# Output projection of cross attention: one 128-wide matmul in place of four 32-wide strips, and an earlier place among the steps

## The diff under test

Each piece of the projection is one matmul on all 128 columns instead of four on strips of 32. The pieces of a chunk may also start at the first idle step behind the step of its last head group, where they started at the first idle step behind the one after. For chunks 0 and 1 this is the same step (74 and 142); for chunk 2 the first piece goes from step 214 to 210 and the last from 242 to 238. `last_piece`, and with it `scaled_step` (246 to 244) and `token_step` (254 to 250), which place VectorE's statistics and normalisation of the early tokens, follow.

```diff
         for c in range(NC - 1):
-            places = [k for k in idle_steps if k > heads_step(c * NG + NG - 1) + 1][:MICRO]
+            places = [k for k in idle_steps if k > heads_step(c * NG + NG - 1)][:MICRO]
             assert places[-1] < heads_step((c + 1) * NG + 1)
...
             def attention_out(c, i, k, n):
-                w = P if c == NC - 1 else 32
-                for r in range(0, P, w):
-                    last = mm(ps[r:r + w, n, part(i % 2)], att[:, k, i * P + r:i * P + r + w], wo[:, k],
-                              start=(k == 0), stop=(k == DK - 1))
+                last = mm(bank(n)[:, part(i % 2)], att[:, k, tok(i)], wo[:, k], start=(k == 0), stop=(k == DK - 1))
                 if i % 2 and k == DK - 1:
                     last.then_inc(S["o_ps"], 1)
```

## The program it belongs to

```python
q = _split_heads(x @ Wq + bq)
k = _split_heads(y @ Wk + bk)
v = _split_heads(y @ Wv + bv)
scores = jnp.einsum('bhqd,bhkd->bhqk', q, k) * scale
weights = jax.nn.softmax(scores, axis=-1)
out = jnp.einsum('bhqk,bhkd->bhqd', weights, v)
out = out.transpose(0, 2, 1, 3).reshape(x.shape[0], x.shape[1], D_ATT)
return out @ Wo + bo                      # added to x
```

## The kernel as it stood

| what | value |
|---|---|
| time, median of 3 (lowest to highest) | 1332.49 us (1332.41 to 1332.74) |
| profiled execution: its own time, its span | 1332.74 us, 1331.0 us |
| busy share of the span: TensorE, ScalarE, VectorE | 92%, 69%, 55% |
| stretch 750 to 800 us (pieces of the projection from 781 us): TensorE, ScalarE busy | 48.01, 49.80 us; 36 exponentials |
| stretch 800 to 850 us (pieces up to 822 us): TensorE, ScalarE busy | 48.36, 49.73 us; 36 exponentials |
| granted TensorE clock in both stretches | 1.00 |
| exponential, 128x1536, mean of one | 1.58 us (its records overlap) |
| projection in strips, 128x32 by 256 columns | 192 records of 0.38 us (24 pieces x 4 strips x 2 passes), the four strips side by side |
| full 128x128 by 256 columns, in the final combine | 256 records, 55.4 us busy in all |

### Profiler output for the unedited kernel

How to read it: one execution, slowest core, us unless ns; L and a number is a source line. 1 busy time by engine, 2 the same in 40 slices (tenths; PEclk the granted TensorE clock), 3 DMA queues, 4 the chain that set the end, 5 groups by cost and what they waited for, 6 DMA issues and landing times.

```text
span 1331.0 us, 19680 instructions
## 1 busy us (share of the span) xinstructions
PE 1221.4 (92%) x7992; PEld 646.0 (49%) x7992; DVE 737.1 (55%) x823; ACT 925.0 (69%) x1213; POOL 397.9 (30%) x286
## 2 busy tenths in 40 slices
PE   8779977899978896999989999999999999999999
PEld 4244533445443463555623333333333345688988
DVE  6999999999999999993351001001002147630011
ACT  5857756687657854762389999999999967832300
POOL 3656766686558665760000000000000000000000
PEclk9779978998988998899989999999999999999999
DMA  6534675243324332559460000000000000204501
GB/s 193 180 116 124 234 214 189 95 160 127 111 79 145 137 131 86 183 152 264 112 175 18 2 2 2 1 2 2 1 2 2 2 33 0 95 1 183 229 16 48
DMA packets 43033, 128.01 MB, mean 96 GB/s; under 512 B 6103, under 2 KB 21400, under 8 KB 39545
## 3 DMA queue, kind: packets, MB, share of 16 engines
q1 hardware_dynamic: 42942, 126.75, 29.4%
HBM read 109.64 MB, written 17.09 MB: 95 GB/s over the span
## 4 chain that ended last, share of the span: by engine, by line
PE 48%; ACT 27%; DVE 16%; issue 8%; DMA 0%; DVEq 0%; POOL 0%; SPq 0%; ACTq 0%
ACT arena L1126 17%; DVE ps L1294 8%; PE ps L1973 6%; PE ps L2194 5%; PE ps L2181 4%; PE ps L2034 4%; PE ps L2328 4%; PE ps L2371 4%; PE ps L2256 4%; ACT ps L881 3%; DVE arena L1305 3%; PE ps L2346 2%; PE ps L2019 2%; PE ps L2359 2%; PE ps L1753 2%
## 5 line engine op out<-in xcount | busy, mean ns | idle before, releaser
L1126 ACT ACTIVATE arena<-ps,bound 128x1536 f32<-128x1536 f32 (+1 forms) x278 | 399.4, 1577 | 5.9 <-PE ps L2181 5.5
L676 POOL TENSOR_TENSOR arena<-arena 128x1024 f32<-128x1024 f32 x127 | 299.5, 2359 | 177.1 <-DVE arena L1305 165.7
L1294 DVE TENSOR_TENSOR_SCAN ps<-ps,arena 128x1024 f32<-128x1024 f32 x122 | 286.5, 2348 | 9.0 <-ACT ps L881 7.0
L2181 PE MATMUL ps<-arena 97*32 97x512 bf16 (+1 forms) x3264 | 235.8, 384 | 15.4 <-ACT arena L1126 13.3
L1973 PE MATMUL ps<-arena,ident 128*128 128x512 f32 x512 | 239.4, 614 | 3.9 <-DVE arena L1305 3.9
L2194 PE MATMUL ps<-arena 128*32 128x512 f32 (+1 forms) x1664 | 225.6, 596 | 3.1 <-DVE arena L1614 2.6
L881 ACT ACTIVATE ps<-arena 128x512 f32<-128x512 f32 x256 | 166.4, 682 | 51.0 <-DVE arena L1305 46.6
L2181 PEld LDWEIGHTS ps<-arena 97*32 97x32 bf16 x3264 | 83.9, 96 | 208.7 <-ACT arena L1126 153.9
L655 POOL TENSOR_TENSOR rstd<-ve,mhalf 128x4 f32<-128x4 f32 (+3 forms) x23 | 25.5, 1110 | 501.8 <-DVE ve L1586 409.9
L1973 PEld LDWEIGHTS ps<-arena,ident 128*128 128x128 f32 x512 | 100.2, 199 | 126.2 <-issue 116.6
L1305 DVE TENSOR_TENSOR arena<-ps,arena 128x1024 f32<-128x1024 f32 x122 | 148.7, 1219 | 11.3 <-DMA arena<-bc_scratch 2.6
(11 more groups left out here) (208 smaller groups left out, 1415.3 us busy)
## 6 DMA issues: line engine op xcount, KB each, us to landing
arena<-bc_scratch SPq DMA_DIRECT2D x128, 512.0 KB, 4.3
arena<-in_mw SPq DMA_DIRECT2D x16, 1024.0 KB, 8.9
qx_scratch<-arena SPq DMA_DIRECT2D x48, 128.0 KB, 2.9
arena<-qx_scratch SPq DMA_DIRECT2D x4, 1536.0 KB
arena<-kx_scratch SPq DMA_DIRECT2D x1, 4803.0 KB
kx_scratch<-arena SPq DMA_DIRECT2D x36, 128.0 KB, 3.7
arena<-vx_scratch SPq DMA_DIRECT2D x1, 3328.0 KB
vx_scratch<-arena SPq DMA_DIRECT2D x6, 512.0 KB, 5.2
```

The source lines that it names most:

```text
L676: product = pool.tensor_tensor(dbu[:, w % DR], du[:, DP * p:DP * p + DP], over(bg[:, w // BG % 2, n % BG], DP), ALU.mult)
L1126: act.activation(flat(prob[k % PSLOTS])[0:n, 0:w], banks(SPAN * (k % 2), SPAN)[0:n, 0:w], ACT.Exp, bias=bound[0:n, 3:4], scale=HD ** -0.5) ...
L1294: dve.tensor_tensor_scan(states, decay_banks(w), flat(dbu[:, w % DR]), carry[:, DP * p, n:n + 1], ALU.mult, ALU.add).then_inc(S["scan_done ...
L2181: last = mm(ps[r:r + w, SPAN * (k % 2) + s % SPAN, :], kx[0:XR + 1, head, b * P + r:b * P + r + w], qx[0:XR + 1, c, head, :], start=True, ...
```

## A guess before measuring

ScalarE was taken to set the pace in cross attention, with TensorE also full in cycles with a projection piece. Sum: 1332.5 + 3.6 + 1.5 - 0.2 = 1337.4 us, range 1333.6 to 1341.5.

## On the chip

The edit cost 0.64% of the run time.

The kernel became slower: 1340.48 us (median of 5, 1338.67 to 1342.51), against 1332.74 us for the kernel before in the same comparison (5 runs, 1332.41 to 1334.34). The ratio is 1.0064 with a 95% interval of 1.0052 to 1.0076. There are 22 further runs of the changed kernel outside this comparison; over all 27 (1338.18 to 1343.64 us) the median is 1342.44 us, so the size of the loss is less sure than this interval says.

What follows compares the result with a forecast made beforehand.

Steps and rivals of the forecast that it cites:

- wide matmul: Projection pieces among strips in cross attention: no saving in streaming, 0.15 us more per piece, 3.6 us for 24 pieces.
- earlier place: Piece 0 of chunk 2, moved to step 210: TensorE stands 1.5 us for the turned attention, ScalarE loses 1.5 us once.
- the gain that was to offset them: Later token work, moved earlier, returns perhaps 0.2 us.
- ScalarE sets the pace in the attention steps: Cross attention, 735 to 1050 us: ScalarE waited only 1.9 us for scores, so next to nothing to win.
- The forecast's way to the faster side: Weights load behind running strips, pieces cost 0.1 us less, earlier token work hides the stall: near 1331 us; faster 0.04.

## Afterwards

### Why the prediction was right on direction and short on size

The kernel took 1340.5 us where 1337.4 us was forecast with a range of 1333.6 to 1341.5. The main cause is the wide matmul among strips: with it alone, at the old places, the kernel took 1337.49 us beside 1332.29 us of the kernel before. The rest is one wait of TensorE at the earlier place and the lower clock behind it. The direction and the two priced causes were right, both costs were too small, the gain that was to offset them did not come, and the fall of the clock was not seen at all. That the time still fell within the range is owed to the range's width, not to the sum.

"The stage" is the time from VectorE's evacuation of the first head group to that of the last; one profiled execution of each kernel was read.

**What bound the stage.** The prediction said that ScalarE sets the pace in the attention steps and that TensorE has no slack in a cycle of four steps with a piece of the projection (5.74 us against 5.72 us without). The second half held, and it is why small costs on TensorE showed in the time in full: with the wide matmul alone the stage grew by 5.0 us. The first half holds only without pieces: in the cycles with pieces, from 780 to 801 us, the chain of waits of the kernel before already ran through TensorE alone, scores, value products and pieces in turn (start us, us, what):

```profile
788.08 0.86 PE ps L2194 x8
788.94 0.65 PE ps L2181 x12
...
792.61 0.43 PE ps L2201 x8
```

**The wide matmul.** The forecast was that nothing is saved in streaming and that a piece costs 0.15 us more, 3.6 us in all: mechanism right, size short. The piece went from 0.43 to 0.63 us in the chain, and the wide matmul alone, with the old places, made the stage 5.0 us longer, 0.21 us per piece. The 0.15 us had been read from four wide transposes, which held the chain 0.58 us; the wide piece held it 0.63 us. The cost comes with turning from strips of 32 to another width: the first weight load and the first matmul of the piece start together, 0.75 us behind the scores, where strips of 32 start at 0.65 us with their first load 0.21 us ahead; and two strips of 64 cost nearly as much as the full 128 (a cycle of 5.88 us against 5.92 us). "TensorEngine Tiling (Array Packing)" of the Trainium skill, in Tiling Modes, Key Properties, says that changing the tiling mode drains TensorE, while different tiles can load weights and multiply in parallel; the 0.10 us later start at both widths agrees with it. How the remaining 0.05 to 0.1 us divides between the open weight load and the way back to strips was not measured apart.

**The earlier place.** The forecast was one stall behind the last heads of chunk 2, in which TensorE stands 1.5 us and ScalarE loses nearly as much: the place and the cause were right, the size was short. TensorE waited 1.91 us for the turned attention. The 1.5 us had been counted from 978.22 us, where the next scores started in the kernel before; but those had themselves waited 0.32 us for ScalarE, and TensorE was free from 977.90 us (977.02 + 0.88). Priced with the clock held at full by filler matmuls, the wait cost 2.0 us: a stage of 381.9 us against 379.9 us with the wide matmul alone.

**The step that was missed: the clock.** The prediction priced the wait as time in which nothing happens and the work behind it at full speed. But in this kernel the granted TensorE clock went from 1.00 to 0.51 behind the 1.91 us of idleness, that is from 2.4 GHz to 1.2 GHz. The piece, the twelve score matmuls and the value product behind it took 3.79 us in place of 2.15 us. With filler matmuls in the wait the clock stayed at 1.00 and the stage was 1.5 us shorter; with the early place alone and strips of 32 throughout the clock fell as well, so the idleness did it and not the wide matmul. "TensorE: Matmul & The Clock Gate" of the Trainium skill, in Part 1, says that a gate passes either half or all of the clock's pulses, by how busy TensorE has lately been; the two levels 0.50 and 1.00 in these rows agree.

**What was to come back.** The 0.2 us expected from the earlier token work did not show beyond 0.1 us: from the last head group's evacuation to the end it was 254.4 us after and 254.5 us before.

**The sum.** The 8.5 us in the stage: 5.0 us for 24 switches from strips to a wide tile (379.9 - 374.9), 2.0 us for one wait on the turned attention (381.9 - 379.9), 1.5 us for the halved clock behind it (383.4 - 381.9). The forecast had 3.6, 1.5, 0 and -0.2. With the early place alone the kernel took 1336.10 us and with the wide matmul alone 1337.49 us, beside 1332.29 us, so the halves add to 9.0 us by medians; the whole change cost 7.7 us in its own comparison, which agrees within the intervals.

**The forecast's way to the faster side** rested on ScalarE's 1.9 us of waits as all that could be won. That view could not carry so much: with the wide matmul alone the stage lost 5.0 us and these waits grew by 0.6 us. The pace of ScalarE has to be read from the distance between starts.

What stays open: how long the clock stays low differs from run to run. It was back within 3.8 us of the end of TensorE's wait in the profiled execution of the changed kernel, and within 6.6 us in that of the early place alone, where the low clock cost 3.1 us and not 1.6 us. The single runs of the latter spread from 1333.46 to 1338.14 us, and the 27 runs of the changed kernel have a median of 1342.44 us, 1.3 us above its profiled execution. A longer time at the low clock would do that, but it was not shown that this is the reason.

### What to carry to other kernels

In a stage where TensorE has no slack, small work between column strips should be written in strips of the same width, even where one wide matmul does the same with a quarter of the instructions: here a change of width cost 0.2 us each time, and fewer instructions gained nothing. Before a piece of work is moved next to its producer in TensorE's order, the producer's chain on the other engine has to be compared with the work in between; if TensorE would stand as long as here (1.91 us), the wait should be charged twice, once for itself (2.0 us here) and once for slower matmuls behind it (1.6 us in one profiled execution, 3.1 us in another). Idle time in an engine's row says nothing where its records overlap; compare the starts.

### What the runs showed of the hardware that I had not expected

- An idle time of 1.91 us of TensorE in the midst of a stage otherwise at full clock sufficed for a fall to 0.50, in both kernels profiled with it; in the changed kernel the work behind it cost 1.64 us more. The short waits that this stage is full of left the clock at 1.00, and so did one of 0.18 us behind filler work. Of the kernel before, TensorE's waits for ScalarE from 700 to 1085 us (total, times, longest):

```profile
PE ps L2181 <- ACT arena L1126: 11.9, 34, 0.4
```

- Two strips of 64 between strips of 32 cost four fifths of what one tile of 128 did: the stage 378.9 us and 379.9 us, against 374.9 us.
